# Splitting the second filter product of a graph network into two 64-row halves

**Trace summary.** One profiled execution on the slowest core, in us unless ns is written; L12 is line 12 of the kernel. 1 busy time (PEld: TensorE's weight loads), 2 busy tenths in 40 slices (PEclk: granted clock), 3 DMA queues, 4 the chain that ended last, 5 costly groups with the idle time before them and its releaser, 6 DMA issues.

```text
span 2961.8 us, 47381 instructions
## 1 busy us (share of the span) xinstructions
PE 2922.9 (99%) x8777; PEld 1186.1 (40%) x8777; DVE 2705.4 (91%) x4624; ACT 2916.7 (98%) x2179; POOL 2533.4 (86%) x1348
## 2 busy tenths in 40 slices
PE   6999999999999999999999999999999999999998
PEld 2444444444444444444444444444444444444443
DVE  4999999999999999999999999999999999999998
ACT  6999999999999999999999999999999999999997
POOL 4888888888888888888898888888888888888886
PEclk8999999999999999999999999999999999999999
DMA  8999999999999999999999999999999999999995
GB/s 233 274 276 277 290 294 293 281 281 269 292 272 288 281 277 298 281 268 285 284 292 283 282 283 285 282 278 285 280 281 282 284 289 281 277 287 278 283 279 153
DMA packets 192676, 822.95 MB, mean 278 GB/s; under 512 B 28689, under 2 KB 61457, under 8 KB 127121
## 3 DMA queue, kind: packets, MB, share of 16 engines
q1 hardware_dynamic: 111376, 556.35, 61.6%
q10 hardware_dynamic: 81280, 266.40, 35.7%
HBM read 814.25 MB, written 8.39 MB: 278 GB/s over the span
## 4 chain that ended last, share of the span: by engine, by line
PE 98%; DMA 1%; DVE 0%; SPq 0%; issue 0%; DVEq 0%; ACT 0%; POOL 0%
PE filt_ps L587 62%; PE z_ps L583 33%; DMA adj_sb<-distances 1%; PE z_ps L602 1%; PE z_ps L594 1%; PE z_ps L598 1%; PE z_ps L603 0%; PE z_ps L591 0%; DVE product L380 0%; SPq L200 0%; DMA squares<-adj_sq 0%; DVE yt L388 0%; SPq L203 0%; SPq L190 0%; SPq L182 0%
## 5 line engine op out<-in xcount | busy, mean ns | idle before, releaser
L285 POOL TENSOR_TENSOR factor<-sq_wide,rft 128x1024 f32<-128x1024 f32 x1024 | 2414.2, 2362 | 393.1 <-DVE product L380 269.3
L587 PE MATMUL filt_ps<-h,weights_sb 128*128 128x512 f32 x4096 | 1898.4, 606 | 16.9 <-DVE product L380 16.2
L380 DVE SCALAR_TENSOR_TENSOR product<-filt_ps,b_col,factor 128x512 f32<-128x512 f32 x2048 | 1518.9, 744 | 141.1 <-PE filt_ps L587 135.1
L388 DVE TENSOR_REDUCE yt<-product 128x4 f32<-128x512 f32 x2048 | 1386.3, 680 | 0.5 <-DVE product L380 0.5
L587 PEld LDWEIGHTS filt_ps<-h,weights_sb 128*128 128x128 f32 x4096 | 736.9, 190 | 1143.4 <-issue 971.0
L511 ACT ACTIVATE soft<-z_ps,weights_sb 128x2048 f32<-128x2048 f32 x512 | 1044.3, 2040 | 20.4 <-PE z_ps L583 20.2
L583 PE MATMUL z_ps<-gauss,weights_sb 64*128 64x512 f32 x4096 | 1026.9, 618 | 1.9 <-ACT soft L511 1.9
L519 ACT ACTIVATE h<-soft 128x2048 f32<-128x2048 f32 x512 | 1019.0, 1990 | 0.2
L500 ACT ACTIVATE sq<-dist_wide,weights_sb 128x1024 f32<-128x1024 f32 x512 | 629.3, 1229 | 8.7 <-DMA weights_sb<-weights 7.5
L583 PEld LDWEIGHTS z_ps<-gauss,weights_sb 64*128 64x128 f32 x4096 | 369.2, 186 | 540.1 <-issue 511.5
L505 ACT ACTIVATE gauss<-sq 128x1024 f32<-128x1024 f32 x512 | 580.4, 1134 | 0.1
(11 more groups left out here) (42 smaller groups left out, 279.0 us busy)
## 6 DMA issues: line engine op xcount, KB each, us to landing
sq_wide<-squares SPq DMA_DIRECT2D x512, 1024.0 KB, 13.2
dist_wide<-distances ACTq DMA_DIRECT2D x1016, 256.0 KB, 8.5
squares<-adj_sq SPq DMA_DIRECT2D x512, 8.0 KB
x_sb<-x_t SPq DMA_DIRECT2D x64, 64.0 KB, 7.8
adj_sb<-distances SPq DMA_DIRECT2D x64, 64.0 KB, 13.9
out_t<-out_sb SPq DMA_DIRECT2D x64, 64.0 KB, 13.5
dist_wide<-distances SPq DMA_DIRECT2D x8, 256.0 KB, 5.7
weights_sb<-weights SPq DMA_DIRECT2D x1, 545.5 KB, 6.2
```

What stands on the lines that cost most here:

```text
L285: nc.gpsimd.tensor_tensor(factor[:, n % R_RING, :, :].rearrange("p u (c j) -> p u c j", c=GROUPS), sq_wide[:, p % RING, :, n % 2, :].rearr ...
L380: nc.vector.scalar_tensor_tensor(out=product[:, c, :], in0=filt_ps[:, c, :], scalar=b2_col[:, 0:1], in1=factor[:, n % R_RING, c % 2, :], o ...
L388: nc.vector.tensor_reduce(yt[:, odd, first:first + (GROUPS - 1) * ROWS + 1:ROWS], product[:, c, :].rearrange("p (r j) -> p r j", r=GROUPS) ...
L587: return nc.tensor.matmul(filt_ps[:, c, :], w2_sb[:, :], h[:, buf, c, :], start=True, stop=True)
```

**Starting point.**

| what | value |
|---|---|
| time, median of 3 runs | 2967.05 us (2964.43 to 2968.46) |
| profiled execution, its own time | 2963.63 us |
| span of that profile | 2961.8 us |
| TensorE busy / VectorE / ScalarE / GpSimd | 99% / 91% / 98% / 86% |
| granted TensorE clock (mean, of 1) | 0.995 |
| DMA | 278 GB/s |

**Reference program.**

```python
# B=64 graphs, N=128 nodes, NG=64 gaussians, NF=128 filters; all fp32
h = maximum(layernorm(x), 0)                             # r below
g = exp(coeff * (e[:, :, :, None] - offsets) ** 2)       # B,N,N,64
h = ssp(einsum('bijf,gf->bijg', g, W1) + b1)             # filter 1, ssp(v) = softplus(v) - ln 2
Wf = einsum('bijf,gf->bijg', h, W2) + b2                 # filter 2, 128 -> 128
y = einsum('bjf,bijf->bif', r @ Wa.T, Wf * A * A)
y = ssp(y @ Wd1.T + bd1) @ Wd2.T + bd2
out = x + y
```

**Patch.** Filter 2 of a chunk is computed as two products with K = 64, one on each half of the array's rows, the second added to the first in PSUM. Each chunk's second half waits on a semaphore until its first half is done. Chunks 0 and 2 and 3 begin on the lower rows, chunk 1 on the upper rows. Filter 1 of chunks 3 and 2 now stands behind the first half of filter 2 of chunk 3, and the counter of finished chunks becomes two counters (chunk 1, and chunks 0, 2, 3).

```diff
-            def filter2(buf, c):
-                return nc.tensor.matmul(filt_ps[:, c, :], w2_sb[:, :], h[:, buf, c, :], start=True, stop=True)
+            def filter2(buf, c, part, first):
+                rows = slice(part * M, (part + 1) * M)
+                return nc.tensor.matmul(filt_ps[:, c, :], w2_sb[rows, :], h[rows, buf, c, :],
+                                        start=first, stop=not first)
...
                 pe.wait_ge(h_done, g + 1)
                 pe.wait_ge(filt_taken, TAKEN_CREDIT - 3 + CHUNKS * g)
-                filter2(buf, 0).then_inc(filt_ready, 1)
+                filter2(buf, 0, low, True).then_inc(half_a, 1)
                 pe.wait_ge(filt_taken, TAKEN_CREDIT - 2 + CHUNKS * g)
-                filter2(buf, 1).then_inc(filt_ready, 1)
+                filter2(buf, 1, high, True).then_inc(half_b, 1)
                 pe.wait_ge(filt_taken, TAKEN_CREDIT - 1 + CHUNKS * g)
-                filter2(buf, 2).then_inc(filt_ready, 1)
+                filter2(buf, 2, low, True).then_inc(half_a, 1)
+                pe.wait_ge(half_a, 3 * g + 1)
+                filter2(buf, 0, high, False).then_inc(filt_b, 1)
+                pe.wait_ge(half_b, g + 1)
+                filter2(buf, 1, low, False).then_inc(filt_a, 1)
+                pe.wait_ge(half_a, 3 * g + 2)
+                filter2(buf, 2, high, False).then_inc(filt_b, 1)
                 if more:
                     pe.wait_ge(z_taken, g + 2)
...
                     filter1(buf, 0)
                     filter1(buf, 1)
-                    filter1(buf, 2).then_inc(z_ready, 1)
+                pe.wait_ge(filt_taken, TAKEN_CREDIT + CHUNKS * g)
+                filter2(buf, 3, low, True).then_inc(half_a, 1)
+                if more:
...
                     filter1(buf, 3).then_inc(z_ready, 1)
-                pe.wait_ge(filt_taken, TAKEN_CREDIT + CHUNKS * g)
-                filter2(buf, 3).then_inc(filt_ready, 1)
+                    filter1(buf, 2).then_inc(z_ready, 1)
+                pe.wait_ge(half_a, 3 * g + 3)
+                filter2(buf, 3, high, False).then_inc(filt_b, 1)
```

ScalarE's log and VectorE's multiplication wait on the new counters:

```diff
-                act.wait_ge(filt_ready, FILT_CREDIT - CHUNKS + CHUNKS * g)
+                act.wait_ge(filt_a, A_CREDIT - 1 + g)
+                act.wait_ge(filt_b, B_CREDIT - 3 + 3 * g)
...
-                dve.wait_ge(filt_ready, FILT_CREDIT + CHUNKS * g + c + 1)
+                if c == 1:
+                    dve.wait_ge(filt_a, A_CREDIT + g + 1)
+                else:
+                    dve.wait_ge(filt_b, B_CREDIT + 3 * g + (c + 3) // 2)
```

More of the change, by code:

```diff
@@ L140, in gnn_kernel @@
         h_done = sem("h_done")
-        filt_ready = sem("filt_ready")
+        half_a = sem("half_a")
+        half_b = sem("half_b")
+        filt_a = sem("filt_a")
+        filt_b = sem("filt_b")
         filt_taken = sem("filt_taken")
@@ L157, in gnn_kernel @@
         out_written = sem("out_written")
-        FILT_CREDIT, TAKEN_CREDIT, SUM_CREDIT, X_CREDIT, OUT_CREDIT = 8, 16, 4, 1, 32
+        A_CREDIT, B_CREDIT, TAKEN_CREDIT, SUM_CREDIT, X_CREDIT, OUT_CREDIT = 2, 6, 16, 4, 1, 32
         FIRST_SLOTS = 3
@@ L618, in pair @@
                 buf = p % 2
+                low, high = 0, 1
                 more = not last or p + 2 < PAIRS
@@ L640, in pair @@
                     filter1(buf, 3).then_inc(z_ready, 1)
-                pe.wait_ge(filt_taken, TAKEN_CREDIT + CHUNKS * g)
-                filter2(buf, 3).then_inc(filt_ready, 1)
-            pe.sem_inc(filt_ready, FILT_CREDIT)
+                    filter1(buf, 2).then_inc(z_ready, 1)
+                pe.wait_ge(half_a, 3 * g + 3)
+                filter2(buf, 3, high, False).then_inc(filt_b, 1)
+            pe.sem_inc(filt_a, A_CREDIT)
+            pe.sem_inc(filt_b, B_CREDIT)
             pe.wait_ge(cleared, 4)
```

**Forecast.** The prediction took ScalarE to bound the kernel. To about 2966 us for no change it added 64 times 0.3 us, 19 us, for the sixth pair's late exp and about 1 us of tail: 2985 us, likely between 2962 and 3030.

**Outcome.** New time over old: 1.0104, so slower.

The changed kernel takes 2998.95 us (median of 4 runs, 2993.89 to 2999.49) against 2965.74 us (4 runs); the ratio is 1.0104, 95% interval 1.0087 to 1.0121, so 33 us more. The profiled execution took 2998.41 us, the mean granted TensorE clock was 0.996 (0.995 before).

What follows compares the result with a forecast made beforehand.

Steps and rivals of the forecast that it cites:

- ScalarE bounds the kernel: Between 100 and 2900 us ScalarE has no idle time; shorter TensorE work gives back at most a few us at the start.
- TensorE only kept step: TensorE is also gap-free, but its ordinary pair is shorter than ScalarE's; its two pairs with extra small products are longer.
- remove both in a pair: The change removes the two changes between the 128-row and the 64-row form in a pair.
- The exp of the sixth pair becomes late, once a batch: In each batch's sixth pair TensorE is ready at 1532.05 us, while the next exp starts at 1531.68.
- The size, 0.3 us a batch: Lateness of the sixth pair's exp, some 0.3 us once per batch; 64 times 0.3 is 19 us.
- the stage from h to the small products: Sixth pair: three upper-half products at about 0.9 us plus a hand-over, about 3.0 us, from 1525.27 to 1528.3.
- the hand-overs from first to second halves: TensorE's waits on itself between halves, estimated at 0.2 to 0.3 us in the sixth pair's first stage.
- The other terms: Sixth pair: small products 0.8 us, to 1529.2; three first-stage turns about 2.7 us, to 1531.9; wake-up 0.15 us.
- The tail: End of the kernel: about 1 us added, since the last pair's first chunk comes a product later.
- the case of no change: Hand-overs cost nothing, the sixth pair stays in time, ScalarE sets the same pace: about 2966 us; chance 0.36.
- 0.57 for slower: Whole kernel: chance 0.57 that the change makes it slower, against 0.07 for faster.

**Why the prediction was right in its mechanism and short in its size.**

**The cause.** The kernel is slower by 33 us (2998.95 against 2965.74 us) because one half product of filter 2, put among the four filter 1 products, makes the exp over z that the sixth pair feeds start 0.49 us late, in 62 of the 64 batches alike. In that pair the small products left TensorE only 0.67 us to spare between h and the exp. With that half left out in the sixth pair alone the kernel took 2973.26 us, 0.17% above the kernel before; with it left out in the first pair alone it took 3001.32 us, 1.1% above, as much as the whole change. With whole products and only the order changed in the sixth pair it took 3000.67 us, with two more changes of form a batch, so the split isn't needed to make the exp late. The half doesn't do it by its own length alone: by an estimate from the starts of the instructions, its turn of 0.86 us against those 0.67 us gives 0.19 us, and the other 0.29 us is the stage before, longer since the split (0.21 us from h to the small products, 0.08 us in these). That longer stage alone costs nothing, as the run without the half shows; the half without the longer stage was not run.

**ScalarE bounds the kernel, so shorter TensorE work brings nothing: right.** ScalarE's passes had no idle time in the old kernel between 100 and 2900 us, and in the new one only 61 waits before the exp, 22.7 us, one per batch. That TensorE only kept step was right in effect, but the tie is tighter than was said: with ScalarE's square halved, the old kernel took 2970.34 us (one run), no less than before, for TensorE's pairs of 5.55 us then set the pace. Both engines had to become faster for a gain. The change alone does shorten TensorE's ordinary pair, to 5.15 us, seen when ScalarE's square was halved in both kernels (2931.24 against 2970.34 us, one run each). The Trainium skill, TensorEngine Tiling (Array Packing), section Key Properties, says that a change of tiling mode drains TensorE; the trace agrees, with 0.40 us for the two changes in an ordinary pair, about 0.2 us each. The prediction let the change remove both in a pair without exception; in the third and the sixth there are still two, since the small products use the whole array.

**The exp of the sixth pair becomes late, once a batch: right.** It was derived from when h is complete, when the exp is due, and what TensorE must do between. The new trace has the wait in that pair and in no other of the batch. The third pair, which has small products too, stays in time.

**The size, 0.3 us a batch, was too small.** It measured 0.49 us. The sum itself ended at 1532.05 us for an exp due at 1531.68, so 0.37 us late; rounded down to 0.3 it gave 19 us for 64 batches, and unrounded it gives 24 us. Most of the rest is the stage from h to the small products: put at about 3.0 us, it took 3.21 us (2.94 us with whole products). It holds the hand-overs from first to second halves, which the sum had, and a change of form before the small products, which it left out (0.52 us from the last second-filter instruction to them, 0.43 us before). The other terms held: the small products 0.87 us against 0.9, and 2.87 us from filter 1 to the exp against 2.85. The missing 0.19 us, over 62 batches, is some 12 of the 14 us between the 2985 us forecast and the 2999 us measured. The tail was put at 1 us; start and end together cost 3 to 4 us.

**What the number alone says is little.** The range, 2962 to 3030 us, also held the case of no change. If a difference below 2% counts as none, both the forecast (0.7%) and the result (1.0%) are no change, a case to which the prediction gave 0.36, against 0.57 for slower. What the runs confirm is the step behind the number: which exp is late, how often and behind what.

**What the prediction did not say.** The half can't just be moved behind filter 1. With that done in the sixth pair alone the kernel took 3010.11 us: the sixth exp came on time, but the half then ran by itself, the weights of its other half waited 0.89 us for it, and the seventh pair's filter 2, with its input long complete, stood behind that wait, so the next exp was late by 0.65 us (6.29 us after the exp before, in place of 5.64). The Trainium skill, TensorE: Matmul & The Clock Gate, Part 3, section The mechanism, says that matmuls start and end in program order; the trace agrees, in that products ready at 1506.91 us were held until 1508.24 us.

**What to carry to other kernels.**

When two engines tie, time saved on one is worth nothing, and what counts is the longest chain from one of the limiting engine's passes to the next; look for the pair or step with the least room, not at the average one. An accumulation in two halves needs other work to lie between them, and any work put ahead of the product that the limiting engine waits for is paid for in full once the room is used. To test a suspect that stands in an ordered queue, take its work away in one place and, as a control, in another; here moving it only moved its cost.

**What the runs showed of the hardware that was not expected.**

Shortened on both TensorE and ScalarE, the kernel gained only 1.3%, and GpSimd then waited 295.3 us for the broadcast loads of the squares (71.5 us in the old kernel), at 285 GB/s moved against 283 GB/s between 100 and 2900 us. So the transfers look like a third limit, close behind the other two; no run takes them away to show it. ScalarE's recorded lengths aren't a measure of its pace: the exp over z is drawn at 2043 ns in the old kernel and 1964 ns in the new one, while in both an ordinary pair takes 5.64 us.
